# All four causal-mask products of an attention unit behind the score products of its fourth head

### What does this kernel compute?

```python
q = rms_norm((x @ wq).reshape(B, L, NUM_HEADS, HEAD_DIM), q_norm_w)   # then rope
k_full = jnp.repeat(jnp.concatenate([k_ctx, k], axis=1), rep, axis=2)
v_full = jnp.repeat(jnp.concatenate([v_ctx, v], axis=1), rep, axis=2)
causal = jnp.where(j > i, -jnp.inf, 0.0)
mask = jnp.concatenate([jnp.zeros((L, T)), causal], axis=1)
scores = jnp.einsum('blhd,bmhd->bhlm', q, k_full) * scale + mask
probs = jax.nn.softmax(scores, axis=-1)
out = jnp.einsum('bhlm,bmhd->blhd', probs, v_full).reshape(B, L, -1) @ wo
```

### What does the change do?

The mask products of heads 0 and 1 move from behind the score products of head 1 to behind those of head 3, ahead of the mask products of heads 2 and 3. The two signals to VectorE keep their places behind the mask products of heads 1 and 3. Nothing else is touched.

```diff
                         mm3(ps[:, i, 0:n], cut(QT, every, j % 2, slice(i * P, i * P + P)), cut(KT, every, g, slice(0, n)), True, True)
+                    for i in range(REP):
+
+                        last = mm(ps[:, i, n - P:n], identb[:, :], causal[:, :], start=False, stop=True, skip_group_check=True)
                         if i % 2:
-
-                            for m in (i - 1, i):
-                                last = mm(ps[:, m, n - P:n], identb[:, :], causal[:, :], start=False, stop=True, skip_group_check=True)
                             last.then_inc(s1_done, 1)
```

### What does the profiler show before the change?

The page is one execution under the profiler, slowest core; times in us unless marked ns, Lnnn a source line. Parts: engine busy times, 40 slices in busy tenths (PEclk is TensorE's granted clock), DMA queues, the critical chain, the costliest instruction groups (busy, mean ns, idle before and its releaser), DMA issues.

```text
span 907.8 us, 13278 instructions
## 1 busy us (share of the span) xinstructions
PE 767.7 (85%) x4178; PEld 619.1 (68%) x4178; DVE 663.0 (73%) x1286; ACT 389.0 (43%) x779; POOL 426.4 (47%) x418
## 2 busy tenths in 40 slices
PE   3506746699989999899989999498999999999995
PEld 3403322477766777677766887387888888888884
DVE  3996935567895679666786776668777778777776
ACT  1203323466665666566755665122223222222321
POOL 3065005455784559546693665303344434434440
PEclk9856768899999999999999999769999999999998
DMA  8212000000000000000000000100111111111111
GB/s 287 112 48 91 1 12 12 1 1 1 1 1 12 0 0 0 0 12 0 0 0 0 1 1 1 52 18 18 52 52 35 52 52 40 47 52 52 35 35 46
DMA packets 15467, 27.97 MB, mean 31 GB/s; under 512 B 1552, under 2 KB 8272, under 8 KB 15184
## 3 DMA queue, kind: packets, MB, share of 16 engines
q1 hardware_dynamic: 13904, 27.07, 9.3%
q10 hardware_dynamic: 1536, 0.56, 0.2%
HBM read 26.58 MB, written 1.05 MB: 30 GB/s over the span
## 4 chain that ended last, share of the span: by engine, by line
PE 66%; DVE 21%; ACT 4%; issue 4%; DMA 2%; SPq 1%; POOL 1%; DVEq 0%; ACTq 0%
PE ps L638 17%; PE ps L639 17%; PE ps L640 17%; PE ps L753 3%; PE ps L765 3%; PE ps L823 3%; DVE nmx L1104 3%; DVE XN L972 2%; PE ps L799 2%; DVE paT_lo L1090 2%; DMA w2f<-in_w2T 1%; ACT qraw L589 1%; ACT qsq L593 1%; DVE qf L1181 1%; DVE big L1036 1%
## 5 line engine op out<-in xcount | busy, mean ns | idle before, releaser
L451 POOL TENSOR_TENSOR W_hi<-W,numbers 128x768 fp32r<-128x768 f32 x34 | 49.9, 1468 | 177.9 <-PE ps L640 177.9
L434 POOL TENSOR_TENSOR pa<-pa,rin 128x384 f32<-128x384 f32 (+1 forms) x64 | 62.4, 976 | 121.3 <-DVE rin L1122 121.2
L1319 DVE SCALAR_TENSOR_TENSOR Y<-ps,c,Y 128x256 f32<-128x256 f32 x272 | 118.0, 475 | 0.4 <-PE ps L640 0.4
L638 PE MATMUL ps<-lnT_hi,W_hi 128*128 128x512 f32 x272 | 108.5, 399 | 0.5 <-ACT sg L614 0.5
L639 PE MATMUL ps<-lnT_lo,W_hi 128*128 128x512 f32 x272 | 108.1, 397 | 0.0
L640 PE MATMUL ps<-lnT_hi,W_lo 128*128 128x512 f32 x272 | 107.3, 394 | 0.0
L619 ACT ACTIVATE hT<-ps 128x512 f32<-128x512 f32 x68 | 40.6, 597 | 143.0 <-PE ps L640 143.0
L529 ACT ACTIVATE pa<-ps,nbq,qsc 128x384 f32<-128x384 f32 (+1 forms) x128 | 91.8, 729 | 5.3 <-DVE nbq L1111 5.3
L523 ACT ACTIVATE paT_hi<-ps 128x512 fp32r<-128x512 f32 x112 | 62.7, 597 | 65.8 <-PE ps L823 65.7
L1251 DVE TENSOR_TENSOR aT<-hT,ps 128x512 f32<-128x512 f32 x68 | 46.8, 689 | 59.7 <-ACT hT L619 59.7
L1090 DVE TENSOR_TENSOR paT_lo<-ps,paT_hi 128x512 fp32r<-128x512 f32 x112 | 73.4, 681 | 19.3 <-ACT paT_hi L523 19.3
(11 more groups left out here) (225 smaller groups left out, 2004.3 us busy)
## 6 DMA issues: line engine op xcount, KB each, us to landing
W<-in_experts SPq DMA_DIRECT2D x34, 384.0 KB, 3.0
stag<-in_wq SPq DMA_DIRECT2D x2, 1024.0 KB, 8.5
stag<-in_wo SPq DMA_DIRECT2D x2, 1024.0 KB, 5.4
X<-in_x SPq DMA_DIRECT2D x4, 256.0 KB, 5.0
ctxT<-in_ctxT_in SPq DMA_DIRECT2D x1, 1024.0 KB, 10.6
ctx_sb<-in_ctx_in SPq DMA_DIRECT2D x1, 1024.0 KB, 13.6
ctB<-in_ctxT_in SPq DMA_DIRECT2D x4, 256.0 KB, 2.6
out_dram<-X SPq DMA_DIRECT2D x1, 1024.0 KB, 4.5
```

The source lines that it names most:

```text
L434: nc.gpsimd.tensor_tensor(pa[:, s, i, 0:n], pa[:, s, i, 0:n], rin[:, s, i:i + 1].to_broadcast([P, n]), ALU.mult).then_inc(pn_done, 1)
L451: link(nc.gpsimd.tensor_tensor(W_p[0][:, e, :], W[:, e, :], numbers[:, 0:1].to_broadcast([P, EW]), ALU.mult), w_hi, x + 1)
L638: mm(out, lhs[0], rhs[0], start=start, stop=False)
L1319: nc.vector.scalar_tensor_tensor(out=Y[:, t, :], in0=ps[:, 4 + 2 * a + i // 2, (t % 2) * D:(t % 2 + 1) * D], scalar=c[:, t, bass.ds(e, 1)] ...
```

### What were the times without the change?

| | us |
|---|---|
| time, median of 3 runs (range) | 905.92 (905.79 to 907.85) |
| profiled execution: time / span | 909.54 / 907.8 |
| TensorE busy (share of the span) | 767.7 (85%) |
| VectorE busy | 663.0 (73%) |
| ScalarE busy | 389.0 (43%) |
| GpSimd busy | 426.4 (47%) |
| TensorE busy in 300 to 350 us (attention) | 48.91 of 50 |
| VectorE busy in 300 to 350 us | 35.97 of 50 |

### Did it help?

New time over old: 1.0191, so slower.

The changed kernel takes 926.0 us (median of six, 922.87 to 926.7) against 906.41 us (median of six, 905.79 to 907.99): a ratio of 1.0191, 95% interval 1.0171 to 1.0211. It is slower by 19.6 us. The profiled execution took 926.36 us, with a span of 924.6 us.

The account below looks back on a forecast made before the run. TensorE was taken to set the attention's pace, closely followed by VectorE. Losses of 6.3, 1.4 and 1.6 us made 9.3, less some 1.5 for saved switches, so about 7.5 us slower: 913.0 us, between 908.5 and 917.0.

Parts of the forecast that it names:

- The direction: Whole kernel: slower by over 0.3% at chance 0.80, within 0.3% at 0.14, faster by over 0.3% at 0.06.
- the main path: Attention: a unit's first maximum waits for six more score products, VectorE starts late, and TensorE waits for the query sum.
- Four-tile units, 0.9 us each: Four first units of batches and three four-tile units of the last batch: 7 x 0.9 = 6.3 us lost.
- Units with a key tile, no loss: Units 1 to 4 of the first three batches: 1.9 us of key-tile products stand between, so the delay should vanish.
- Seventh units of the first three batches, half of the delay (0.45 us each): Three units where the query sum is stretched to 1.52 us: about half the delay lost, 3 x 0.45 = 1.4 us.
- Three-tile units, 0.26 us each: Six three-tile units without key tile: about 0.26 us of delay each, 1.6 us together.
- Saved switches, 0.08 us a unit: TensorE's switch back from bf16 goes once a unit: 2.6 us over 32 units, some 1.5 us counted where TensorE leads.

### Why was the prediction wrong?

The forecast was slower, 913.0 us between 908.5 and 917.0; the time was 926.0 us. The direction and the main path were right, the size was not. Two terms failed: the clock of TensorE, which the sum put at nothing and which took about 8 us, and the loss of the three-tile units, 1.6 us in the sum and 4.2 us in the traces. The forecast's own arithmetic is loose by less than that: 9.3 us less 1.5 is 7.8 and not 7.5 us, and 905.9 us with 7.5 added is 913.4.

**The main cause.** VectorE gets the first pair of heads only after all four heads' score products, and its whole run of work behind them starts late; TensorE waits for its result. With the mask products in their old places and only the first signal given late, the kernel took 928.58 us, against 926.0 us with the change and 906.4 us before. VectorE's wait ahead of the maxima grew from 0.3 to 18.9 us over the kernel, TensorE's wait for the low halves of the probabilities from 4.1 to 20.0 us with the change. With all four mask products given early, and the first signal with them, nothing was lost (906.93 us against 907.21; the mask of two heads was left out there), so four mask products in a row are not the cause.

**Four-tile units, 0.9 us each: right.** Those without a key tile lost 0.99 us as first units of a batch and 1.03 us in the last batch. TensorE's new wait there is for the low halves of the probabilities, 0.91 to 0.96 us; the one for the query sum, which the forecast named, stayed at 0.54 us. With the first pair moved only behind the third head they lost 0.30 to 0.32 us. That signal comes 0.69 us later, and VectorE had begun its maxima 0.43 us after the signal before, so 0.26 us go beyond this slack.

**Units with a key tile, no loss: right.** They were 0.03 to 0.12 us shorter.

**Seventh units of the first three batches, half of the delay (0.45 us each): not borne out.** The one that kept the full clock took 14.73 us, against 14.72 us before: the query sum, which GpSimd had stretched to 1.52 us, took 0.76 us after the late start and made it up. In the other two the query sum ran into a later operation of GpSimd and took 2.56 and 2.55 us, TensorE waited 2.42 us for it, the clock fell, and the units took 16.43 and 17.19 us. The kernel before had falls in two of the three as well (16.31 and 15.58 us), so the three together grew by 1.7 us, in which waits and clock are not told apart.

**Three-tile units, 0.26 us each: too small.** They lost 0.70 us. The late start was 0.3 us, much as forecast, but it pushed the tiny scaling of the maxima into GpSimd's next operation, which held it 0.4 us longer (0.78 us instead of 0.38). With that scaling made from one tensor operand at a time, the loss fell to 0.26 us (11.18 us against 10.92). Over six units the loss is 4.2 us where 1.6 were set down. With seven four-tile units at 1.0 us that makes an estimate of 11.2 us, close to the 11 us of waits below. The Trainium skill, "GPSIMD Engine Reference", section 8, says that GpSimd shares its SBUF interfaces with VectorE and contends with VectorE's instructions that have two SBUF inputs; the trace agrees, 0.78 us with two inputs and 0.33 us for two operations with one.

**Saved switches, 0.08 us a unit: too large.** From the first score product to the transposes TensorE needed 3.09 us before and 3.04 us after; with all four mask products behind the second head it was 3.09 us too, and the time did not move (ratio 0.9993).

**What the sum did not have at all: the clock.** This is the step that failed most. The sum added waits as if TensorE ran on at 2.4 GHz behind them. Span times mean clock, the span that would be left if all time at the lower clock counted half, grew from 838.6 to 849.6 us, so about 11 us are waits, against 7.5 us forecast. The time that the half clock took grew from 66.9 to 74.8 us, another 8 us; waits inside stretches at the lower clock count half in it. It went with the delay of the signal: 66.0 us with the mask products early, 69.7 with the first pair behind the third head, 74.8 with the change and 76.9 with the late signal alone. In two first units of batches in the same run, both with waits of about 0.95 and 0.54 us, a fall cost 1.6 us: they took 13.31 and 11.73 us, at a mean clock of 0.57 and 1.00 in the 4 us behind the waits. The start of the attention, of which the forecast counted at most one unit at 0.9 us, is such a place too: TensorE's first wait for the query sum grew from 1.65 to 2.67 us, the clock behind it was 0.50 instead of 1.00, and the first two units of the first batch took 24.71 us instead of 21.22. The number of falls was read from the traces, not steered: with ten idle products in each wait the runs went from 918.27 to 925.6 us, at 849 to 851 us of span times clock in each of them, and falls vanished in two units and came in another. So that the added waits bring the added falls is argued from these comparisons, and why one wait brings a fall and its twin none stays open. The Trainium skill, "TensorE: Matmul & The Clock Gate", Part 1, says that the chip's watch on activity runs free of the kernel; twin waits with different outcomes fit that, and no run here tests it.

### What carries over to other kernels?

When a signal moves later, compare it with the moment at which its consumer is ready, unit by unit: up to that slack the delay is free (three-tile units behind the third head, -0.03 us), beyond it nearly every nanosecond is lost where the producer soon waits for that consumer. Then look at what the delayed engine runs into: a short operation that another engine holds up can double a delay, as 0.3 us became 0.7. And where a change opens waits on TensorE, add the granted clock to the sum: here a wait of about a microsecond was followed by 1.6 us more in one unit and by nothing in its twin.

### What was not expected of the hardware?

A scaling of two numbers for each partition lasted from 0.14 to 1.35 us, by what GpSimd was doing at its start, and where it was long it ended with GpSimd's operation (259.28 and 259.26 us, with 1.35 us before the change). Not every operation of GpSimd holds it: beside the one that makes the query's scale (4 numbers a partition, 1.02 us) it took 0.16 us. And with idle products in the waits, four runs of one kernel differ almost one to one by their clock: 918.27 and 925.6 us lie 7.3 us apart, and the half clock took 66.0 and 73.0 us of them.
